# First attention layer of a two-layer graph transformer: transposes on two 64-row tiles and a new order of the tensor engine's work

### What is the reference?

```python
# x: (8, 1024, 384), adj: (8, 1024, 1024)
def layer0(x, attn_bias, ...):                    # attn_bias is adj
    q, k, v = (split_heads(x @ w + b) for w, b in ((wq, bq), (wk, bk), (wv, bv)))
    scores = einsum('bhqd,bhkd->bhqk', q, k) * 48 ** -0.5
    attn = softmax(scores + attn_bias[:, None], axis=-1)
    ctx = einsum('bhij,bhjd->bhid', attn, v)      # back to (8, 1024, 384)
    x = rmsnorm(x + ctx @ wo + bo)
    return rmsnorm(x + silu(x @ w1 + b1) @ w2 + b2)
x = layernorm(x + layer0(x, adj, ...))
x = layernorm(x + layer1(x, adj, ...))            # 12 heads of 32, masked by adj
```

### What does the change do?

In the first layer a transpose of 128x128 becomes two of 64 rows each, one on rows 0 to 63 of the array and one on rows 64 to 127, issued in turn, each into a bank of its own; the copies to PT take the 64 queries of one bank instead of four blocks of keys. All transposes of a step now wait for both copies that free their banks. The order in an odd step is now: transposes, first half of OT's transpose, first half of the scores, second half of OT's transpose, second half of the scores. On VectorE the scaling by 1/sum stands ahead of the sums of the same step instead of one step later, and the reciprocal one step earlier. The second layer keeps its work.

```diff
+        def pt_half(l, i, part):
+            dst, src = PT[:, pt_slot(i), :, :], ps[:, t_bank(i, part), :]
+            if l == 0:
+                return dst[:, :, part * 64:part * 64 + 64], src.rearrange("p (k q) -> p k q", k=QT)
+            return dst[:, part * 4:part * 4 + 4, :], src.rearrange("p (k q) -> p k q", k=4)
...
         def scaled_at(l, i):
-            return copied_at(l, i - 1)
+            return copied_at(l, i - l)
...
-                            nc.scalar.copy(PT[:, pt_slot(i), 0:4, :], ps[:, t_bank(i, 0), :].rearrange("p (k q) -> p k q", k=4)
-                                           ).then_inc(pt_evacA, 1)
+                            nc.scalar.copy(*pt_half(l, i, 0)).then_inc(pt_evacA, 1)
...
-                        if i >= 2 and last_of_group(l, i - 2):
-                            g = (i - 2) // G
+                        last = i - 1 - l
+                        if last >= 0 and last_of_group(l, last):
+                            g = last // G
...
+            def pair_scores(b, s, c):
+                t, h = s // HEADS[0], s % HEADS[0]
+                if c == 0:
+                    if s >= 2:
+                        pe.wait_ge(sum_ready, b * NSTEP + s)
...
+                sl = slice(c * CH, (c + 1) * CH)
+                for p, (qp, kp) in enumerate(((0, 0), (1, 0), (0, 1))):
+                    for j in range(2):
+                        mm = pe.matmul(ps[:, 2 * j + c, :], half_rows(0, qp, h + j)[:, t * P:(t + 1) * P],
+                                       half_rows(1, kp, h + j)[:, sl], start=(p == 0), stop=(p == 2))
+                        if c == NC - 1 and p == 2:
+                            mm.then_inc(scores_ready, 1)
+            def turn_rows(b, g, j):
+                at = slice(64 * j, 64 * j + 64)
+                if j == 0:
+                    wait_alone(pe, ot_evac, b * NGROUP + g + 1)
+                else:
+                    wait_alone(pe, ob_half, b * GROUPS[0] + g + 1)
+                pe.transpose(ps[:, 7, at], OT[at, g % 2, :], ident[at, at]).then_inc((ob_half, ob_ready)[j], 1)
+            def turn_step(b, i):
...
+                if i >= 2:
+                    wait_evac_b(pe, b, 0, i - 1, acts_b(0, i - 2))
+                if i >= 1:
+                    pe.wait_ge(pt_evacA, b * NSTEP + i)
+                wait_alone(pe, exp_ready, b * NSTEP + i + 1)
+                for k in range(QT):
+                    for j in range(2):
+                        at = slice(64 * j, 64 * j + 64)
+                        mm = pe.transpose(ps[:, t_bank(i, j), k * 64:(k + 1) * 64],
+                                          t_slot(0, i)[at, k * P:(k + 1) * P], ident[at, at])
+                        if k == QT - 1:
+                            mm.then_inc(pt_ready, 1)
...
-                        if l == 0 and s < n and s % 2 == 0:
+                        if l == 0 and i < 0 and s % 2 == 0:
                             for c in range(NC):
+                                pair_scores(b, s, c)
...
-                        if 0 <= i < n:
+                        if l == 0 and 0 <= i < n:
+                            turn_step(b, i)
+                        if l == 1 and 0 <= i < n:
...
                         g = copied_at(l, i)
-                        if g is not None:
+                        if l == 0 and i >= 0:
+                            for c in range(NC):
+                                if g is not None:
+                                    turn_rows(b, g, c)
+                                if s < n and s % 2 == 0:
+                                    pair_scores(b, s, c)
+                        elif g is not None:
                             pe.wait_ge(ot_evac, b * NGROUP + GROUP0[l] + g + 1)
                             pe.transpose(ps[:, 7, 0:P], OT[:, g % 2, :], ident[:]).then_inc(ob_ready, 1)
```

More of the change, by code:

```diff
@@ L263, in gnn_kernel @@
         ot_evac = sem("ot_evac")
+        ob_half = sem("ob_half")
         ob_ready = sem("ob_ready")
@@ L893, in _ @@
                                     wait_stacks(act, b, l, KT - 1, q)
-                            nc.scalar.copy(PT[:, pt_slot(i), 0:4, :], ps[:, t_bank(i, 0), :].rearrange("p (k q) -> p k q", k=4)
-                                           ).then_inc(pt_evacA, 1)
+                            nc.scalar.copy(*pt_half(l, i, 0)).then_inc(pt_evacA, 1)
                             if acts_b(l, i):
                                 act.wait_ge(pt_ready, b * 2 * NSTEP + 2 * (STEP0[l] + i) + 2)
-                                nc.scalar.copy(PT[:, pt_slot(i), 4:8, :],
-                                               ps[:, t_bank(i, 1), :].rearrange("p (k q) -> p k q", k=4)
-                                               ).then_inc(pt_evacB[1], 1)
+                                nc.scalar.copy(*pt_half(l, i, 1)).then_inc(pt_evacB[1], 1)
                         for s in exps_at(l, i):
@@ L1030, in _ @@
                                     wait_stacks(dve, b, l, KT - 1, q)
-                            nc.vector.tensor_copy(PT[:, pt_slot(i), 4:8, :],
-                                                  ps[:, t_bank(i, 1), :].rearrange("p (k q) -> p k q", k=4)
-                                                  ).then_inc(pt_evacB[0], 1)
+                            nc.vector.tensor_copy(*pt_half(l, i, 1)).then_inc(pt_evacB[0], 1)
                         if i == n:
@@ L1040, in _ @@
                                     lo_unit(dve, b, 2, k)
-                        if i >= 2 and last_of_group(l, i - 2):
-                            g = (i - 2) // G
+                        last = i - 1 - l
+                        if last >= 0 and last_of_group(l, last):
+                            g = last // G
                             t, h0 = g * G // HEADS[l], g * G % HEADS[l]
-                            dve.wait_ge(exp_ready, b * NSTEP + STEP0[l] + i - 1)
+                            dve.wait_ge(exp_ready, b * NSTEP + STEP0[l] + last + 1)
                             nc.vector.reciprocal(rsum[:, t, h0:h0 + G], rsum[:, t, h0:h0 + G]).then_inc(recip_ready, 1)
@@ L1127, in head_scores @@
                 mm.then_inc(scores_ready, 1)
+            def pair_scores(b, s, c):
[3 more added lines that the diff above has]
+                        pe.wait_ge(sum_ready, b * NSTEP + s)
+                    if t == 0 and h < EXTRA:
+                        pe.wait_ge(proj_done, b * 2 * PROJ + done("qk", h + 1, 1))
+                    elif t == 0:
+                        for q in range(2):
+                            wait_stacks(pe, b, 0, KT - 1, q)
+                sl = slice(c * CH, (c + 1) * CH)
[13 more added lines that the diff above has]
+            def turn_step(b, i):
+                for part in range(2):
+                    if 2 * i + part < 3:
+                        pe.wait_ge(proj_done, b * 2 * PROJ + 1 + last_in_bank(0, PROJ, t_bank(i, part)))
+                if i >= 2:
[10 more added lines that the diff above has]
+                            mm.then_inc(pt_ready, 1)
             for n in range(KT):
@@ L1142, in _ @@
                         s = i + AHEAD
-                        if l == 0 and s < n and s % 2 == 0:
[L1144 to L1153, removed]
-                            for c in range(NC):
[L1155 to L1161, removed]
+                        if l == 0 and i < 0 and s % 2 == 0:
+                            for c in range(NC):
+                                pair_scores(b, s, c)
                         early = scores_at(1, i) if l == 1 else ()
```

### Where does the old version spend its time?

The page is one execution under the profiler, slowest core; times in us unless marked ns, Lnnn a source line. Parts: engine busy times, 40 slices in busy tenths (PEclk is TensorE's granted clock), DMA queues, the critical chain, the costliest instruction groups (busy, mean ns, idle before and its releaser), DMA issues.

```text
span 4716.3 us, 122959 instructions
## 1 busy us (share of the span) xinstructions
PE 4506.8 (96%) x44044; PEld 3892.4 (83%) x44044; DVE 3090.7 (66%) x5896; ACT 3099.0 (66%) x5901; POOL 1132.6 (24%) x1206
## 2 busy tenths in 40 slices
PE   1999999999999999999999999999999999999998
PEld 1888888888888788887888878888788887888877
DVE  2564876549765597646966469664795548956488
ACT  2663876649675496755967459574695737956388
POOL 1012420224302342023410234102341024310343
PEclk9999999999999999999999999999999999999999
DMA  7131221321203312023120231202312113122131
GB/s 276 48 124 36 62 69 37 119 64 42 74 24 119 70 38 76 24 115 74 40 70 24 115 75 43 71 20 114 81 45 67 54 76 88 48 57 102 38 80 59
DMA packets 112138, 337.09 MB, mean 71 GB/s; under 512 B 20416, under 2 KB 43584, under 8 KB 107968
## 3 DMA queue, kind: packets, MB, share of 16 engines
q1 hardware_dynamic: 101424, 305.66, 20.0%
q0 software_dynamic: 10128, 23.62, 2.4%
HBM read 236.01 MB, written 30.28 MB: 56 GB/s over the span
## 4 chain that ended last, share of the span: by engine, by line
issue 47%; PE 37%; POOL 8%; DMA 3%; DVE 2%; ACT 2%; SPq 1%; POOLq 0%; DVEq 0%; ACTq 0%
PE ps L1179 15%; PE ps L1214 8%; PE ps L1125 7%; POOL stat L528 2%; PE ps L1066 2%; PE ps L1068 2%; PE ps L1067 2%; DMA arena<-stg 1%; POOL O L773 1%; POOL X L762 1%; POOL X L769 1%; POOL stat L526 1%; SPq L412 1%; ACT arena L422 1%; DMA O<-in_L_gnn_w 1%
## 5 line engine op out<-in xcount | busy, mean ns | idle before, releaser
L1017 DVE CUSTOM_DVE_ANT_0 T<-ps,A 128x1024 f32<-128x1024 f32 x1184 | 1431.7, 1221 | 498.6 <-PE ps L1158 478.7
L905 ACT ACTIVATE T<-T,nmax 128x1024 f32<-128x1024 f32 x1264 | 1462.6, 1161 | 18.9 <-DVE nmax L1017 18.8
L1179 PE MATMUL ps<-ident,T 128*128 128x128 f32 x10112 | 1327.2, 276 | 3.3 <-ACT PT L894 3.2
L1179 PEld LDWEIGHTS ps<-ident,T 128*128 128x128 f32 x10112 | 1141.8, 141 | 210.7 <-issue 128.2
L894 ACT COPY PT<-ps 128x512 f32<-128x512 f32 x1280 | 745.0, 583 | 473.3 <-PE ps L1179 471.9
L1214 PE MATMUL ps<-PT,V 128*48 128x128 f32 (+1 forms) x20480 | 875.6, 274 | 0.0
L1214 PEld LDWEIGHTS ps<-PT,V 128*48 128x48 f32 (+1 forms) x20480 | 760.0, 115 | 109.2 <-issue 103.9
L526 POOL TENSOR_TENSOR stat<-stat,small 128x1 f32<-128x1 f32 x256 | 67.6, 264 | 2622.3 <-ACT V L913 2012.8
L1031 DVE COPY PT<-ps 128x512 f32<-128x512 f32 x832 | 571.8, 687 | 114.0 <-PE ps L1179 113.6
L1125 PE MATMUL ps<-arena 96*128 96x512 f32 x1536 | 555.7, 443 | 20.8 <-DVE nmax L1017 18.8
L1158 PE MATMUL ps<-arena 48*128 48x512 f32 x3072 | 424.5, 408 | 0.0
(11 more groups left out here) (112 smaller groups left out, 6401.2 us busy)
## 6 DMA issues: line engine op xcount, KB each, us to landing
arena<-split_ff SPq DMA_DIRECT2D x96, 768.0 KB, 15.1
A<-in_adj SPq DMA_DIRECT2D x120, 512.0 KB, 3.5
wqk<-split_qk SPq DMA_DIRECT2D x100, 384.0 KB, 5.0
wv<-split_v SPq DMA_DIRECT2D x17, 1152.0 KB, 7.3
arena<-stg SPq DMA_DIRECT2D x120, 128.0 KB, 5.9
X<-in_x SPq DMA_DIRECT2D x72, 192.0 KB, 4.4
out<-O SPq DMA_DIRECT2D x64, 192.0 KB, 1.9
arena<-stg SPq DMA_DIRECT2D x160, 64.0 KB, 3.1
```

The lines of the kernel that those rows point to most:

```text
L905: nc.scalar.activation(t_slot(l, s), t_slot(l, s), ACT.Exp, bias=nmax[:, t, h:h + 1], scale=-1.0, accum_out=rsum[:, t, h:h + 1]).then_inc( ...
L1017: nc.vector.tensor_tensor_reduce(t_slot(l, s).rearrange("p (a n) -> p a n", a=2), ps[:, 2 * (s % 2):2 * (s % 2) + 2, :], adj_rows(l, t).re ...
L1179: mm = pe.transpose(ps[:, t_bank(i, part), k * P:(k + 1) * P], t_slot(l, i)[:, kk * P:(kk + 1) * P], ident[:])
```

### How long did it take before?

| What | Value |
|---|---|
| time before, median of 3 runs (lowest, highest) | 4721.16 us (4716.61, 4721.39) |
| profiled execution: time, and span of the profile | 4718.86 us, 4716.3 us |
| granted clock of TensorE, mean | 0.992 |
| busy: matmul (PE), weight load (PEld) | 4506.8 us (96%), 3892.4 us (83%) |
| busy: VectorE (DVE), ScalarE (ACT), GpSimd (POOL) | 3090.7 us (66%), 3099.0 us (66%), 1132.6 us (24%) |
| L1179 matmul, transposes of T, both layers, x10112 | 1327.2 us, 276 ns each |
| L1214 matmul, products with V, both layers, x20480 | 875.6 us, 274 ns each |
| L1158 matmul, scores of the first layer, x3072 | 424.5 us, 408 ns each |
| chain of waits that ended last | issue 47%, PE 37%, POOL 8%, DMA 3% |

### Did it help?

Change in run time: -3.3%.

The kernel after the change took 4566.9 us (median of 4 runs, 4564.91 to 4570.13), against 4720.66 us for the kernel before (4716.61 to 4721.39, 4 runs in the same session). The ratio is 0.9671, with a 95% interval of 0.9659 to 0.9684: 153.8 us or 3.3% less.

A forecast was written before the change was run, and what follows sets the result against it. The prediction took TensorE to bound the first layer's attention, busy without a gap. A net saving of 0.8 us in each of 256 pairs of steps, 205 us, gave 4,515 us, with a range of 4,455 to 4,625 us.

The forecast's parts named there:

- its estimate of 0.065 to 0.075 us for a pair of transposes: First layer's attention, TensorE: two 64-column transposes side by side take little over half of one 128-column transpose's 0.12 us.
- the products would absorb this: First layer's attention: both copies of a step start later, and the products between absorb that; no size given.
- ScalarE came as near to the limit as forecast: First layer's attention: ScalarE needs 4.0 us of a 4.7 us pair of steps, close to the bound but not binding.
- the fear of the wait for OT's copy: First layer's attention: OT's copy hides behind one group of transposes only (0.55 us), so TensorE may wait 0.1 to 0.2 us.
- 0.4 us a step, 0.8 a pair: First layer's transposes of T: a step's group takes 0.55 us, not about 0.95; over 256 pairs this saves 205 us.
- one shape of tiles for transposes and scores: First layer, TensorE: transposes and scores share one tile shape, which may save another 0.1 us at the change of shape.
- The other side: First layer: 64-row transposes cost 0.12 us each, not side by side; kernel about 5,180 us; slower by over 0.2%: chance 0.09.

### Why was the prediction right, and its saving 51 us too large?

**What was forecast.** The prediction gave 4,515 us, range 4,455 to 4,625: a saving of 0.8 us in each of 256 pairs of steps of the first layer, 205 us. Measured: 4566.9 us against 4720.66, 153.8 us less.

**The main cause of the measured outcome is that two 64-row transposes run at the same time on the two halves of the array.** TensorE bounds the first layer's attention before and after, and a group of transposes of one step went from about 0.95 us to 0.57 and 0.71 us. With the same sixteen transposes all put on the first tile the kernel took 4764.3 us and a pair of steps 5.52 us, against 4566.9 us and 4.79 us with two tiles; the profile shows four transposes under way in a window of 0.02 us in place of eight. With full 128-row transposes in the new order it took 4775.9 us, 5.64 us a pair: in that order the tiles are worth 0.85 us a pair, and the order itself costs 0.16 against the 5.48 us of before. The prediction read this from the scores of the kernel before, which already ran on two such tiles with overlapping loads and matmuls, and that reading held: its estimate of 0.065 to 0.075 us for a pair of transposes compares with (0.71 - 0.225) / 7 = 0.069 us in the trace (sixteen take 0.71 us, the last one 0.225).

The Trainium skill, page "TensorEngine Tiling (Array Packing)", section Key Properties, says that different tiles can load weights and multiply in parallel; the trace agrees, with eight transposes and six loads under way in one 0.02 us window, against four and three when all are on one tile.

**The order was rightly seen as a means.** Each step's transposes now wait for both copies of the step before. With the tiles but the old order of TensorE and VectorE the kernel took 4784.9 us: TensorE stands 0.70 us in every pair for ScalarE's copy, because only OT's transpose lies between the two groups. In the new order the products lie between them on one side and the scores on the other, and no such wait is left in the steady part. The prediction had said that the products would absorb this, without saying that the old order would not have. It also left out that the scaling had to move: with it back in its old place the kernel took 4876.6 us, with a wait of 1.32 us a pair ahead of the products.

**ScalarE came as near to the limit as forecast and does not bind; the fear of the wait for OT's copy was too large.** The forecast gave ScalarE 4.0 of 4.7 us; it was busy 34.93 of 40 us, while TensorE has no gap. For OT's copy 0.1 to 0.2 us a pair were forecast; with OT's halves put behind the scores a pair is only 0.05 us shorter, 4.74 us (4556.9 us in all).

**The step that was mis-sized is the term "0.4 us a step, 0.8 a pair".** It took the price of a pair of transposes for the price of the whole group, and every pair of steps for a steady one. Nothing stood in the sum for either.

- *The steady pair saved 0.69 us, not 0.8: 5.48 us before, 4.79 after.* The forecast set 0.55 us for a new group against 0.95 for an old one. The old 0.95 us held the cost of a change between kinds of work (full transposes follow each other every 0.11 us in the trace of the kernel before, so eight are 0.88); the new one has it too. The odd step's group takes 0.57 us, but the even step's takes 0.71. In the trace of the kernel after, one stream of eight transposes runs from 232.37 us on and the other from 232.50; their last ones start at 232.80 and 232.93, and the products follow at 233.08. That the late stream is the tile on which the last half of OT's transpose and the last scores ran is argued, not shown. Nor did one shape of tiles for transposes and scores save the 0.1 us that was hoped for: scores with OT's transpose took about 1.68 us before and take 1.62. Over 256 pairs 0.11 us are 28 us.
- *At both ends of each graph TensorE waits where it did not before.* The kernel after, waits of TensorE in the first layer's attention (us in all, times, longest), all eight graphs; then TensorE and ScalarE at the start of the first graph and TensorE at its end:

```profile
PE ps L1178 <- issue: 5.8, 8, 0.7
PE ps L1178 <- ACT PT L902: 3.9, 8, 0.6
PE ps L1162 <- ACT OT L885: 3.7, 8, 0.5
PE ps L1149 <- issue: 3.3, 8, 0.5
PE ps L1162 <- PE ps L1162: 1.2, 8, 0.2
```

```profile
142.25 0.71 PE L1178 MATMUL ps<-ident,T 64*128 64x64 f32 x16
143.00 0.59 ACT L902 COPY PT<-ps 128x512 f32<-128x512 f32 x1 [5.09 <-PE ps L1178]
143.68 0.71 PE L1178 MATMUL ps<-ident,T 64*128 64x64 f32 x16 [0.72 <-issue]
...
149.49 1.19 PE L1149 MATMUL ps<-arena 48*128 48x512 f32 x7 [0.44 <-issue]
...
289.29 0.71 PE L1178 MATMUL ps<-ident,T 64*128 64x64 f32 x16 [0.49 <-ACT PT L902]
```

The five waits of the list are 17.9 us together. The kernel before has one wait a graph there, 0.36 us ahead of the last transpose of OT, 2.9 us in all. So some 15 us are lost in waits. At the start there are no products yet between the transposes of steps 0 and 1, so TensorE waits 0.72 us until ScalarE's copy is done (143.00 + 0.59). At the end there are no scores left to lie between the odd and the even step, and it waits 0.49 us for ScalarE's copy of the odd step. The wait of 0.44 us ahead of the scores of heads 6 and 7 has no cause that the profile names. In the code the scores wait there for rows that DMAs bring, but for 9 us ahead of it no DMA moves anything in this graph (the last two numbers of the window below), so no late transfer is the reason; it stays open.

```profile
140.30:149.50 9.20, 8.04 (x123) 7.04 (x121) 6.00 (x13) 6.24 (x13) 2.58 (x3) 1.00 0.00 0
```

Taken together: from the second group of scores of a graph to the first product behind the attention the kernel before takes 178.98 us in the first graph (139.76 to 318.74) and the kernel after 160.05 us (137.31 to 297.36). That is 18.9 us less, and 18.8 to 19.2 us in each of the eight graphs, 152 us in all; outside these stretches the kernel before is ahead by under 1 us. Of the 53 us to the forecast 205, 28 are the steady pairs and 15 the waits; some 10 us are not traced further.

**The other side** was that each 64-row transpose would cost as much as a full one, 5,180 us (by its own figures, 1.9 us a step in place of 0.95, a pair takes 1.9 and not 1.8 us more, and the kernel 5,207 us). It did not come near: even on one tile a transpose of 64 columns takes 1.08 / 16 = 0.07 us where a full one of 128 took 0.11, and that kernel stayed at 4764.3 us.

### What carries over to other kernels?

On an engine that is busy without a gap, look in the trace for work that already runs in the form you plan: the scores' overlapping loads and matmuls priced the new transposes to within 0.01 us a pair before anything was built. When a piece gets shorter, ask of each wait what it used to hide behind: here the same tiles were worth 154 us in one order, made the kernel 65 us slower than before in another (4784.9 against 4719.5), and 157 us slower with VectorE's small scaling a step too late (4876.6, a single run). Take the saving of a piece from start to start of its neighbours, with the changes between kinds of work on both sides, and count the first and the last rounds of a pipeline apart from the steady ones: there the work that hides a wait is missing.

### What did the runs show of the hardware that was not expected?

- The two 64-row tiles keep no common order. With all of the first tile's transposes issued ahead of the second's, the kernel took only 4610.95 us, 44 us more than with the two in turn, and scores issued later started on the first tile (231.81 us) before the second tile's last transposes (231.85 us). The Trainium skill, page "TensorE: Matmul & The Clock Gate", section Part 3: Packing small matmuls — row/col tiling, says that matmuls start and end in program order; that trace shows starts out of order across tiles, and the measurement decides.
- The first score matmuls behind the transposes run as long as those behind the products did, though transposes and scores now share tiles of 64 rows by 128 columns. Groups under way at the start of the scores, windows of 0.03 us: the kernel before (behind the products), the kernel after, and the kernel with OT's halves behind the scores (there a window of 0.02 us); last, in that kernel, a window three pairs of score matmuls later (count, busy us and mean ns of one):

```profile
L1158 PE MATMUL ps<-arena 48*128 48x512 f32 x2 | 0.5, 498 | 0.0
```

```profile
L1149 PE MATMUL ps<-arena 48*128 48x512 f32 x2 | 0.5, 491 | 0.0
```

```profile
L1149 PE MATMUL ps<-arena 48*128 48x512 f32 x2 | 0.5, 473 | 0.0
...
L1149 PE MATMUL ps<-arena 48*128 48x512 f32 x3 | 0.6, 389 | 0.0
```

  The first two take 473 to 498 ns, later ones 389. One shape of tiles did not make the change from one kind of work to the other free. The Trainium skill, page "TensorEngine Tiling (Array Packing)", section Key Properties, says that changing the tiling mode drains the engine. The order alone, with full transposes and so one change of shape more, cost about 0.16 us a pair (5.64 against 5.48), which agrees with it, though that kernel differs in the order too; but some 0.1 us is lost here where the mode stays, which the page's rule does not tell.
- Writing PT in runs of 64 elements in place of 128-column blocks cost the copies next to nothing: in the first layer's attention (225 to 305 us) ScalarE's first copy of a step took 585 ns before and 587 ns after, its second 592 and 592, VectorE's 686 and 686.
